# Three weight loads placed between the stacking transfers of layer 0's keys, and GpSimd's splits spread over more head groups

## The edit

The load of layer 1's wk1 is issued behind the stacking transfers of pair 2, that of wv1 behind pair 4's, and that of layer 0's output weights wo0 behind pair 6's. fside comes right behind the last pair; wq1 still waits until all stacking transfers have landed, since it lies in the memory of their sources. GpSimd makes splits 8 and 9 ahead of the reciprocals of group 3, and only 10 and 11 behind them.

```diff
-SPLIT = (range(0), range(4, 6), range(6, 8), range(0), range(8, 12))
+SPLIT = (range(0), range(4, 6), range(6, 8), range(8, 10), range(10, 12))
+BESIDE_STACK = {2: "wk1", 4: "wv1", 6: "wo0"}
...
                         for at in (part * w, (part + 2) * w):
                             sp.dma_start(k0[at:at + w, p, :].bitcast(F32),
                                          src[i * w:(i + 1) * w, c, :].bitcast(F32)).then_inc(K0S[p], 16)
-            load("wo0")
-
-            load("wk1")
+                    if p in BESIDE_STACK:
+                        load(BESIDE_STACK[p])
+            load("fside")
             for p in range(PAIRS):
                 sp.wait_ge(K0S[p], 64)
-            for name in ("wq1", "wv1", "fside"):
-                load(name)
+            load("wq1")
```

## What the kernel has to compute

```python
def xattn0(x, ctx):                       # 512 x 256 queries, 1024 x 256 context, per batch
    q, k, v = x @ wq.T + bq, ctx @ wk.T + bk, ctx @ wv.T + bv    # 16 heads of 16
    p = softmax(q @ k.T / 4 + mask)       # per head
    return (p @ v) @ wo.T + bo

def xattn1(x, ctx):                       # 16 heads of 64
    q, k, v = x @ Wq.T, ctx @ Wk.T, ctx @ Wv.T
    p = softmax(q @ k.T / 16 + bias)
    return (p @ v) @ Wp.T

x = x + tanh(g_xattn[0]) * xattn0(layernorm(x), ctx)
x = x + tanh(g_ffn[0]) * (quant_int8(layernorm(x)) @ (ternary - 1).T + bias)
x = x + tanh(g_xattn[1]) * xattn1(layernorm(x), ctx)
x = x + tanh(g_ffn[1]) * swiglu_fp4(layernorm(x))
```

## The kernel as it stood

| what | value |
|---|---|
| median of 3 runs | 193.1 us (193.07 to 210.95) |
| profiled execution, its own time | 192.83 us |
| its span on the slowest core (6) | 191.0 us; the 8 cores 187.8 to 191.0 |
| busy: TensorE, VectorE, ScalarE, GpSimd | 92%, 75%, 63%, 31% of the span |
| granted TensorE clock, core 6 | 0.991 of full speed |
| issue of the 32 stacking transfers | 15.63 to 37.63 us |
| attention 0, first scores to last group | 21.6 to 62.7 us |

### Its profile

One profiled execution on the slowest core, in us unless ns is written; L12 is line 12 of the kernel. 1 busy time (PEld: TensorE's weight loads), 2 busy tenths in 40 slices (PEclk: granted clock), 3 DMA queues, 4 the chain that ended last, 5 costly groups with the idle time before them and its releaser, 6 DMA issues.

```text
span 191.0 us, 4232 instructions; the slowest of 8 cores (187.8 to 191.0 us)
## 1 busy us (share of the span) xinstructions
PE 175.1 (92%) x1653; PEld 143.5 (75%) x1654; DVE 142.7 (75%) x321; ACT 120.6 (63%) x212; POOL 59.8 (31%) x70
## 2 busy tenths in 40 slices
PE   7468999999898999999999999999999998987793
PEld 7236887777676789888887888878788877885682
DVE  3037899979699987884869788766687896395993
ACT  5343869999966056369465776747667696176430
POOL 8009560000857920000004633426224555200000
PEclk9969999999999999999999999999999999999999
DMA  4883979989979600000000000000003200000000
GB/s 121 172 243 84 208 179 207 208 201 293 310 238 266 264 7 0 0 0 3 2 0 5 0 0 3 0 0 5 0 0 129 94 2 3 0 3 0 0 3 27
DMA packets 5251, 15.68 MB, mean 82 GB/s; under 512 B 1008, under 2 KB 2032, under 8 KB 4336
## 3 DMA queue, kind: packets, MB, share of 16 engines
q1 hardware_dynamic: 4800, 15.21, 29.0%
q10 hardware_dynamic: 432, 0.20, 0.5%
HBM read 11.09 MB, written 0.13 MB: 59 GB/s over the span
## 4 chain that ended last, share of the span: by engine, by line
PE 52%; DVE 18%; SPq 11%; DMA 9%; issue 4%; ACT 3%; POOL 2%; DVEq 0%; POOLq 0%; ACTq 0%
SPq L373 10%; PE ps_j L538 7%; PE ps_t L549 7%; PE ps_t L555 7%; PE ps_s L614 7%; PE ps_o L665 6%; DMA t_wk<-wk_dram 5%; DMA t_ctxT<-ctxT_dram 5%; PE ps_s L538 3%; PE ps_j L549 2%; PE ps_t L806 2%; PE ps_s L711 2%; PE ps_s L831 2%; PE ps_o L538 2%; POOL t_wk_lo L417 1%
## 5 line engine op out<-in xcount | busy, mean ns | idle before, releaser
L892 ACT ACTIVATE t_probs<-t_probs,t_negmax 128x1024 f32<-128x1024 f32 x32 | 37.0, 1155 | 8.2 <-DVE t_negmax L1137 8.1
L904 ACT ACTIVATE t_pt<-ps_t 128x512 f32<-128x512 f32 x43 | 24.0, 597 | 12.2 <-PE ps_t L555 12.0
L555 PE MATMUL ps_t<-t_ident,t_probs 128*128 128x128 f32 x216 | 29.9, 276 | 0.8 <-DVE t_pt L1157 0.8
L555 PEld LDWEIGHTS ps_t<-t_ident,t_probs 128*128 128x128 f32 x216 | 24.3, 140 | 6.7 <-issue 3.1
L665 PE MATMUL ps_o<-t_pt,t_v 128*64 128x128 f32 (+1 forms) x416 | 23.1, 279 | 0.9 <-DVE t_attn L1171 0.9
L1137 DVE CUSTOM_DVE_ANT_0 t_probs<-ps_s,t_mask_bias 128x1024 f32<-128x1024 f32 x16 | 19.4, 1219 | 2.3 <-PE ps_s L598 2.2
L665 PEld LDWEIGHTS ps_o<-t_pt,t_v 128*64 128x64 f32 (+1 forms) x416 | 16.5, 124 | 5.3 <-issue 4.2
L484 POOL TENSOR_TENSOR t_w_fp<-t_w_fp,t_wblk 128x512 bf16<-128x512 bf16 x12 | 12.7, 1059 | 24.6 <-DVE t_w_fp L1390 24.6
L1137 DVE CUSTOM_DVE_ANT_0 t_probs<-ps_s,t_fside 128x1024 f32<-128x1024 f32 x16 | 19.4, 1215 | 0.4 <-PE ps_s L614 0.4
L457 POOL TENSOR_SCALAR t_rec_wide<-t_rec 128x128 f32<-128x128 f32 x12 | 4.1, 344 | 44.1 <-DVE t_rec L1148 27.8
L727 PE MATMUL ps_t<-t_clock 128*128 128x128 bf16 x214 | 14.2, 233 | 2.8 <-POOL t_clock L397 1.0
(11 more groups left out here) (253 smaller groups left out, 434.0 us busy)
## 6 DMA issues: line engine op xcount, KB each, us to landing
t_w_raw<-w_ff_dram SPq DMA_DIRECT2D x3, 1024.0 KB, 12.1
t_k<-t_k_hi SPq DMA_DIRECT2D x16, 128.0 KB, 2.4
t_k<-t_k_lo SPq DMA_DIRECT2D x16, 128.0 KB, 2.4
t_wk<-wk_dram SPq DMA_DIRECT2D x1, 1024.0 KB, 9.4
t_wq<-wq_dram SPq DMA_DIRECT2D x1, 1024.0 KB, 11.2
t_wv<-wv_dram SPq DMA_DIRECT2D x1, 1024.0 KB, 14.4
t_wp<-wp_dram SPq DMA_DIRECT2D x1, 1024.0 KB, 7.0
t_ctxT<-ctxT_dram SPq DMA_DIRECT2D x2, 256.0 KB, 4.4
```

The costliest lines, as they stand in the source:

```text
L555: mm = pe.transpose(bank[:, i * P:(i + 1) * P], piece, eye)
L892: act.activation(probs[:, t % NB, :], probs[:, t % NB, :], ACT.Exp, scale=-1.0, bias=negmax[:, n, t:t + 1], accum_out=den[:, n, t:t + 1]). ...
L904: act.activation(pt[:, g % 2, t % L.side, chunks, :].rearrange("p c q -> p (c q)"), turn_bank(L, t, half)[0], ACT.Copy).then_inc(s["copyac ...
```

## Forecast, written ahead of the run

Attention 0 was taken as paced by its loop of scores, maxima and turned probabilities, about 2.1 us per head on TensorE and VectorE. Sum: 193.1 - 0.9 + 0.6 = 192.8 us, range 191.3 to 195.0 us.

## Measured

Change in run time: +2.4%.

The changed kernel took 197.25 us (median of 6 runs) against 193.26 us before; the ratio is 1.0237, with a 95% interval of 1.0192 to 1.0281. The prediction of 192.8 us, with a range up to 195.0, missed. The kernel is slower beyond the noise; whether by more than 2% stays open, since the interval holds 2%. One of the six runs before took 210.95 us, and the ratio and its interval leave such slow runs out, so the ratio is not the quotient of the two medians.

The account below looks back on a forecast made before the run.

Parts of the forecast that it names:

- the step that failed: Stacking transfers behind wk1: load lands near 31.3 us, pair 3 near 33; loss 0.6 us, 0 to 2.5 possible.
- That wk1 comes so early that GpSimd no longer holds back group 1's reciprocals: Attention 0, group 1: wk1 about 13 us earlier, splits done some 6 us before the reciprocals; gain 0.9 us.
- That a late pair costs only its own delay: Attention 0's loop: a later pair's delay counts only beyond the first's; the 0.6 us loss passes on almost whole.
- That the moved splits cost nothing: GpSimd's tail: moving splits off it gains nothing findable, TensorE being busy at layer 1's first projections; no cost was put on it.
- That pairs 5 and 7 would be late as well, the strongest way to a slower time: Attention 0: 1 MB loads delay pairs 3, 5, 7 by 5 us together, about 197.2 us; slower by over 2% had 0.06.

## Afterwards

### Why the prediction was wrong

The main cause of the loss is the 1 MB load of wk1, issued ahead of the stacking transfers of pair 3, the small ones that bring the keys of heads 6 and 7 to their place. TensorE's scores of head 6 wait for them, and started 3.51 us behind those of head 5 in the mean of the eight cores, up to 5.51 us, where it was 1.90 us. With half of that load moved behind the last pair the mean was 1.97 us and the kernel took 194.37 us instead of 197.25 us. With the splits put back to their old places too it took 193.35 us, and before the change 192.8 to 193.3 us. So of the 4.0 us lost, about 2.9 hang on the size of that load, and 1.0 on the places of the splits.

With the splits put back and the whole load left ahead of pair 3 the kernel took 197.05 us: beside waits that differ by 3 us from core to core, the 1.0 us does not show in the time. With the splits moved and the loads left where they were it took 198.12 us, by a wait of 3.89 us for group 3's reciprocals that the changed kernel does not have.

On the page before, wk1 itself has this row, which bears on the step that failed:

```profile
t_wk<-wk_dram SPq DMA_DIRECT2D x1, 1024.0 KB, 9.4
```

Point by point:

- **That wk1 comes so early that GpSimd no longer holds back group 1's reciprocals, worth 0.9 us.** The wait went, but the size was read from the profile's core alone. Before the change only three cores lost anything at this place: 0.7 us on core 6, 0.2 on core 4 and 0.1 on core 0. Of this 0.2 us was lost again on every core: on core 2 the stretch from group 0 to group 1 was 8.51 us before and 8.73 us after, since the splits of wv1 now start beside VectorE's TENSOR_SCALAR of group 0, which took 0.50 us instead of 0.29. Since the slowest core sets the time, the gain counts only as long as no other core becomes slower.
- **That the load lands 7.0 us after issue, and pair 3 near 33 us, for a loss of 0.6 us (0 to 2.5).** This is the step that failed. Mechanism and place were right, the size was not. The 7.0 us were those of a load of another stage with nothing beside it. The nearer row, that of wk1 itself in its old place, had 9.4 us. After the change wk1 took 6.8 to 8.6 us on seven cores and 10.7 on the slowest, 8.0 in the mean, and pair 3 was complete 1.5 to 3.0 us behind it. The forecast's own terms gave a later time than it wrote: a load that lands at 31.3 us and four transfers of 0.6 us make 33.7 us, 0.8 us behind the 32.86 us at which head 6 had read the pair. On the core where wk1 took no more than 6.8 us, head 6 was still 1.3 us late. On the core that waited least the loss was 0.8 us, on the one that waited most 3.6 us, and the kernel pays for the most. On that one the DMA engines also moved only 8 GB/s for 2 us behind the issue of wk1.
- **That a late pair costs only its own delay.** On the core that waited most the granted clock went from full to 0.50 (1.2 GHz) after TensorE had stood idle for 3.37 us, and the next two heads took 1.26 us longer. With only the loads changed, two cores showed the same, for 2.0 and 2.4 us.
- **That the moved splits cost nothing.** This step looked for their gain and not for what they run beside. Splits 8 and 9, the second half of wk1, now start in the same moment as VectorE's work on the group before: its TENSOR_SCALAR of 128x128 took 1.35 us beside GpSimd's TENSOR_TENSOR, and 0.29 us with the splits in their old place. That is 1.07 us on each of the eight cores. The Trainium skill, SBUF — State Buffer, section Who interferes with whom, states that VectorE in a two-port mode, which a tensor_scalar can enter, and GpSimd lock each other out for a whole instruction. The trace agrees: both instructions ended together, at 54.96 and 55.05 us. In which mode VectorE ran, no run shows. Before the change every core's trace showed the same collision at the tail of attention 0, where this instruction took 1.22 to 1.23 us.
- **That pairs 5 and 7 would be late as well, the strongest way to a slower time, 197.2 us.** The time was met, but by another way, and so by luck. Pair 5 cost 0.3 us on one core and 0.1 on another after the change, pair 7 nothing; what the forecast put on three pairs lay in pair 3, the clock and the splits.

The sum on the slowest core of each trace, up to the last product with wo0 (64.45 and 68.07 us): the start of head 0 and heads 1 to 3 differ by -1.4 us, which is not the change's (core 1 started head 3 at 24.8 us before it and at 25.4 us after); head 6 +3.6; heads 7 and 8 at the lower clock +1.3; from head 8 to group 1, the gain of 0.7 and the 0.2 lost again, -0.5; group 1 to group 2 +1.1; the last group's reciprocals -0.4. Together 3.6 to 3.7 us.

### What to carry to other kernels

A transfer that the next instruction waits for should have no large load ahead of it unless its slack exceeds that load's landing time in this very stage, on the slowest core; here, cutting the load and sending ahead only the half that is needed first kept the early start and left 0.06 of 1.61 us of the mean wait. A load put into another queue is not out of the way: here the stacking transfers beside it landed in 7.4 us (median of one core) instead of 2.4. When work is moved on GpSimd, look at what VectorE does at that moment, and read every core, since the time is that of the worst.

### What was not expected of the hardware

- Behind the issue of wk1 some cores' DMA engines stood nearly still for 2 to 3 us (8 GB/s on core 1 after the change; at most 66 GB/s on cores 1, 3 and 4 with the loads alone), although transfers inside SBUF were in the queue behind it. With the load in ScalarE's queue the share on core 1 was still only 0.50 for 4 us. On each core with such a hole the load took 9.7 to 10.7 us, and 6.7 to 8.6 us on the others of the same two executions, so 2 to 3 us of the longest waits are the hole (an estimate from these times). In the two kernels with half the load ahead no core moved less than 80 GB/s over 2 us. Holes of 1 us stand before the change too (8 GB/s on core 1 from 27 to 28 us), with no such load among the transfers. Whether the cores compete for HBM there was not tried, and the cause stays open.
- Halving the load made it land only 1.8 us sooner in the mean (6.3 us instead of 8.0), but took away 1.54 us of 1.61 us of mean wait, since on seven of the eight cores the wait had been no longer than 1.8 us.
- The loads in their new places leave about 0.3% (ratio 0.9998 to 1.0066, so that it may be nothing) even with half of wk1 ahead and the old splits. Waits of 1.5 us for pair 5 on one core and of 0.8 us for pair 3 on another stand there, and 0.2 us more from group 0 to group 1 on all eight. The latter is the collision of VectorE and GpSimd once more, as on core 2, first before the change, then after it:

```profile
43.54 0.29 DVE L1174 TENSOR_SCALAR t_attn<-t_attn,t_cols 128x128 f32<-128x128 f32 x1
```

```profile
44.87 0.62 POOL L415 TENSOR_SCALAR t_wv_hi<-t_wv 128x512 fp32r<-128x512 f32 x1
...
45.06 0.50 DVE L1174 TENSOR_SCALAR t_attn<-t_attn,t_cols 128x128 f32<-128x128 f32 x1
```
